# Decays of eight of sixteen scan units written to a PSUM bank in a decoder layer

### What does this kernel compute?

```python
def step(state, xs):
    d_t, B_t, C_t, u_t = xs
    dA = jnp.exp(d_t[..., None] * A)          # the decays
    state = state * dA + (d_t * u_t)[..., None] * B_t[:, None, :]
    y_t = jnp.einsum('ben,bn->be', state, C_t)
    return (state, y_t)
```

### Which lines change?

The decays of units 5, 6, 7, 8, 10, 11, 13 and 15 of a middle stage go to `gen[1]` instead of the SBUF buffers. The late small sums of a middle stage all use `gen[0]`. The order in which ScalarE makes the decays, and the step at which it makes them, change: `RATES` names the step, `MADE` the order. Before unit 5's decays one small activation writes the zeros of the first column. The first stage keeps its order and buffers.

```diff
+MADE = [0, 1, 2, 3, 4, 5, 6, 7, 9, 8, 10, 12, 11, 14, 13, 15]
+BANKED = (5, 6, 7, 8, 10, 11, 13, 15)
+RATES = {1: (3,), 2: (4,), 4: (6,), 5: (7,), 6: (9, 8), 7: (10, 12), 8: (11,), 9: (14, 13), 10: (15,)}
...
+        def gen_at(b, i):
+            return i % 2 if b == 0 or i < G_SC + 8 else 0
+        def decay_of(b, i):
+            return v3(gen[1][:], S) if b > 0 and i in BANKED else decay[:, i % 2]
...
-                need(act, "state_ready", b, max(i - 1, 0))
+                to = decay_of(b, i)
+                if b == 0 or i not in BANKED:
+                    need(act, "state_ready", b, max(i - 1, 0))
+                elif i == BANKED[0]:
+                    need(act, "sc_ready", b, 7)
+                    act.activation(to[:, :, 0:1], mhalf[:].unsqueeze(2), ACT.Copy, scale=0.0)
+                else:
+                    need(act, "state_ready", b, max(k for k in BANKED if k < i) + 1)
                 for n in range(UN):
                     s_ = c * UN + n
-                    act.activation(decay[:, i % 2, n, 1:], delta[:, j, 1:], ACT.Exp, scale=nega[:, j, s_:s_ + 1]
+                    act.activation(to[:, n, 1:], delta[:, j, 1:], ACT.Exp, scale=nega[:, j, s_:s_ + 1]
                                    ).then_inc(sem["decay_ready"], 1)
...
-                        for i in SCANS[n]:
-                            if i + 2 < UNITS:
-                                decays(b, i + 2)
+                        if n == 0:
+                            decays(b, 2)
+                        if n == 4:
+                            decays(b, 5)
+                        for i in RATES.get(n, ()):
+                            decays(b, i)
                         if n == 7:
                             norm_lin(b)
...
-                need(dve, "decay_ready", b, UN * (i + 1))
+                need(dve, "decay_ready", b, UN * (MADE.index(i) + 1))
                 need(dve, "drive_ready", b, i + 1)
                 unit = flat(ring[:, i % RING])
-                dve.tensor_tensor_scan(unit, flat(decay[:, i % 2]), unit, 0.0,
+                dve.tensor_tensor_scan(unit, flat(decay_of(b, i)), unit, 0.0,
                                        ALU.mult, ALU.add).then_inc(sem["state_ready"], 1)
```

More of the change, by code:

```diff
@@ L625, in bank @@
                 need(act, "gen_filled", b, i + 1)
-                return v3(gen[i % 2][:], S)
+                return v3(gen[gen_at(b, i)][:], S)
             def conv_input(b):
@@ L908, in gen_free @@
                 readers = [READ[name] for name in order(b)] + GEN_END
-                if i >= 2:
-                    name, n = readers[i - 2]
+                earlier = [k for k in range(i) if gen_at(b, k) == gen_at(b, i)]
+                if earlier:
+                    name, n = readers[earlier[-1]]
                     need(pe, name, b, n)
-                else:
+                elif b == 1:
                     last = max(k for k in range(len(readers)) if k % 2 == i % 2)
                     need(pe, readers[last][0], b, 0)
+                elif gen_at(b, i) == 0:
+                    need(pe, "zT_ready", b, 0)
+                else:
+                    need(pe, "state_ready", b, 0)
             def xf_free(fb, i):
@@ L930, in gen_bank @@
                 gen_free(b, i)
-                return v3(gen[i % 2][:], n)
+                return v3(gen[gen_at(b, i)][:], n)
             def project(b, name, w):
@@ L1151, in token_z @@
                 need(pe, "r2_ready", b, 1)
-                g = v3(gen[G_Z % 2][:], H)
+                g = v3(gen[gen_at(b, G_Z)][:], H)
                 for t in range(NT):
@@ L1161, in group_mean @@
                 need(pe, "gn_step", b, 5)
-                mm(gen[G_MEAN % 2][:, 0:4], headavg[:], gmv[:].rearrange("p t s -> p (t s)"), start=True, stop=True
+                mm(gen[gen_at(b, G_MEAN)][:, 0:4], headavg[:], gmv[:].rearrange("p t s -> p (t s)"), start=True, stop=True
                    ).then_inc(sem["gen_filled"], 1)
@@ L1168, in group_var @@
                 need(pe, "gn_step", b, 8)
-                mm(gen[G_VAR % 2][:, 0:2], headavg[:], gsq[:], start=True, stop=True).then_inc(sem["gen_filled"], 1)
+                mm(gen[gen_at(b, G_VAR)][:, 0:2], headavg[:], gsq[:], start=True, stop=True).then_inc(sem["gen_filled"], 1)
             def attention_out(b):
@@ L1174, in attention_out @@
                 need(pe, "ro_ready", b, 1)
-                g = v3(gen[G_OUT % 2][:], H)
+                g = v3(gen[gen_at(b, G_OUT)][:], H)
                 for t in range(NT):
@@ L1623, in group_mean @@
                 need(dve, "gen_filled", b, G_MEAN + 1)
-                dve.tensor_tensor(gavg[:], gen[G_MEAN % 2][:, 0:4].rearrange("p (t s) -> p t s", t=2), geps[:],
+                dve.tensor_tensor(gavg[:], gen[gen_at(b, G_MEAN)][:, 0:4].rearrange("p (t s) -> p t s", t=2), geps[:],
                                   ALU.add).then_inc(sem["gn_step"], 1)
@@ L1633, in group_var @@
                 need(dve, "gen_filled", b, G_VAR + 1)
-                dve.tensor_tensor(gvar[:], gen[G_VAR % 2][:, 0:2], gavg[:, :, 1], ALU.add).then_inc(sem["gn_step"], 1)
+                dve.tensor_tensor(gvar[:], gen[gen_at(b, G_VAR)][:, 0:2], gavg[:, :, 1], ALU.add).then_inc(sem["gn_step"], 1)
             def group_scale(b):
```

### What does the profiler show before the change?

How to read it: one execution, slowest core, us unless ns; L and a number is a source line. 1 busy time by engine, 2 the same in 40 slices (tenths; PEclk the granted TensorE clock), 3 DMA queues, 4 the chain that set the end, 5 groups by cost and what they waited for, 6 DMA issues and landing times. The chain is left out here.

```text
span 458.6 us, 6976 instructions
## 1 busy us (share of the span) xinstructions
PE 402.1 (88%) x2488; PEld 330.7 (72%) x2488; DVE 333.2 (73%) x633; ACT 207.9 (45%) x493; POOL 235.4 (51%) x215
## 2 busy tenths in 40 slices
PE   3869776699999899799999898899999996989993
PEld 2645564477679797577789787577798885779992
DVE  4385857728989997878889997689899976542234
ACT  2698774558543323477533333587434322221110
POOL 6068596016884954047857852059848651051121
PEclk9989967789999999999999999999999997899998
DMA  7989200030112111130231210200212000000000
GB/s 235 111 340 319 109 22 1 4 92 24 48 47 91 47 59 24 22 83 16 69 94 47 73 55 0 95 25 23 93 47 91 25 0 1 0 24 2 0 1 24
DMA packets 14963, 28.46 MB, mean 62 GB/s; under 512 B 1864, under 2 KB 5712, under 8 KB 14672
## 3 DMA queue, kind: packets, MB, share of 16 engines
q1 hardware_dynamic: 14016, 24.18, 18.2%
q10 hardware_dynamic: 912, 3.83, 2.1%
HBM read 26.56 MB, written 1.44 MB: 61 GB/s over the span
## 5 line engine op out<-in xcount | busy, mean ns | idle before, releaser
L904 PE MATMUL xf<-am,wsplit 128*128 128x256 f32 x672 | 95.9, 292 | 1.9 <-DVE work L1704 1.3
L904 PEld LDWEIGHTS xf<-am,wsplit 128*128 128x128 f32 x672 | 85.2, 189 | 7.5 <-issue 4.8
L620 ACT ACTIVATE decay<-dt_w,nega 128x255 f32<-128x255 f32 x128 | 57.7, 501 | 63.2 <-DVE ring L1458 56.6
L478 POOL TENSOR_TENSOR ring<-cv,brow 128x512 f32<-128x512 f32 x48 | 74.3, 1566 | 19.4 <-PE acc L904 19.2
L1458 DVE TENSOR_TENSOR_SCAN ring<-decay,ring 128x512 f32<-128x512 f32 x48 | 72.8, 1517 | 0.0
L904 PE MATMUL a2p<-work,wff_sb 128*128 128x256 f32 x224 | 58.7, 384 | 3.7 <-POOL work L589 3.7
L589 POOL TENSOR_TENSOR work<-work,ratioT 128x256 f32<-128x256 f32 x28 | 28.6, 1022 | 62.4 <-DVE work L1704 57.0
L871 ACT ACTIVATE fth<-xf 128x256 f32<-128x256 f32 x56 | 21.0, 375 | 69.5 <-PE xf L904 69.5
L1468 DVE TENSOR_TENSOR ring<-ring,crow 128x512 f32<-128x512 f32 x48 | 49.2, 1026 | 2.4
L904 PE MATMUL acc<-ident,ring 128*128 128x128 f32 x256 | 39.7, 284 | 12.1 <-POOL ring L523 6.3
L904 PE MATMUL xf<-x2s,wsplit 128*128 128x256 f32 x336 | 48.5, 293 | 0.5 <-ACT work L847 0.5
(11 more groups left out here) (210 smaller groups left out, 672.3 us busy)
## 6 DMA issues: line engine op xcount, KB each, us to landing
brow<-bc_dram SPq DMA_DIRECT2D x24, 256.0 KB, 3.3
crow<-bc_dram SPq DMA_DIRECT2D x24, 256.0 KB, 3.2
work<-in_wsp SPq DMA_DIRECT2D x2, 896.0 KB, 7.8
wff_sb<-in_wff SPq DMA_DIRECT2D x2, 896.0 KB, 8.3
am<-bc_dram ACTq DMA_DIRECT2D x1, 1536.0 KB, 10.3
wattn_sb<-in_wattn SPq DMA_DIRECT2D x1, 1280.0 KB, 5.6
xT_sb<-in_xT SPq DMA_DIRECT2D x4, 256.0 KB, 3.8
xn_sb<-in_x SPq DMA_DIRECT2D x4, 256.0 KB, 3.0
```

Of the source, the lines that this page charges most:

```text
L478: pool.tensor_tensor(ring[:, i % RING], du[:, j].unsqueeze(1).broadcast_to([P, UN, S]), brow[:, c % 2], ALU.mult).then_inc(sem["drive_read ...
L620: act.activation(decay[:, i % 2, n, 1:], delta[:, j, 1:], ACT.Exp, scale=nega[:, j, s_:s_ + 1]).then_inc(sem["decay_ready"], 1)
L904: return pe.matmul(o, l, r, skip_group_check=True, **kw)
```

### What were the times without the change?

| what | value |
|---|---|
| time, median of 3 runs | 461.92 us (460.15 to 462.39) |
| the profiled execution's own time | 460.4 us |
| its span, mean granted TensorE clock | 458.6 us, 0.951 |
| busy: PE, DVE, ACT, POOL | 402.1, 333.2, 207.9, 235.4 us |
| one middle stage, 263 to 275 us: PE, DVE, ACT, POOL | 11.36, 11.54, 4.01, 6.74 us of 12 |
| tanh of a step on ACT (`fth<-xf`) | 375 ns mean |

### Faster or slower?

The edit cost 0.92% of the run time.

Over 21 executions of each, the kernel before took 460.13 us and the changed kernel 465.04 us in the median. The ratio is 1.0092, with a 95% interval of 1.0071 to 1.0112: slower by 0.92%, or 4.2 us of 460.13. Six of the 21 changed executions took 472 to 474 us, at a mean granted TensorE clock of 0.934 to 0.937 where the others had 0.947 to 0.955; every ratio here leaves such executions out, and the medians do not. The profiled execution took 465.04 us.

The account below looks back on a forecast made before the run. VectorE was taken to set the pace in a middle stage's main part. Waits of 3.5 us, less 0.4 absorbed and 1.9 saved, gave 1.2 us a stage, 3.6 us for three: 465.5 us, range 458.5 to 471.5.

Parts of the forecast that it names:

- VectorE sets the pace of a middle stage: Main part of a middle stage, 210 to 274 us: VectorE runs almost without a gap; the change helps if VectorE gets shorter.
- The scans of units 5, 10 and 11 get 1.4 us a stage shorter: VectorE's scans of 1.74, 1.76 and 1.51 us fall to about 1.2, saving 0.53 + 0.55 + 0.30 = 1.4 us a stage.
- the 1.9 predicted: Saving a stage: 1.4 us from VectorE's scans plus an estimated 0.5 for GpSimd's own operations getting through.
- Late pairs of decays cost 3.5 us of waits a stage: One bank for eight units, so pairs cannot be made ahead: waits sum to 3.5 us, about 0.4 absorbed at the stage's end.
- Unit 5: Its pair follows the tanh of part 4, so its scan starts near 235.1 instead of 233.64: 1.5 us.
- unit 8: Its pair of decays follows unit 9's: a wait of about 0.5 us.
- the tanh of step 8 behind unit 12's pair: Unit 12's pair waits for scan 10 ahead of the group norm's linear step and the tanh of part 8: about 0.8 us.
- unit 13: Its pair follows unit 14's, which waits for scan 12: 0.2 to 1.3 us, say 0.7.
- Net 1.2 us a stage: Waits less absorption and saving, 3.5 - 0.4 - 1.9 = 1.2 us slower a stage, 3.6 us for three stages.

### Why the total was right and its sum was not

The main cause of the outcome: the changed kernel is 0.92% slower by the ratio, 4.2 us (medians 465.04 and 460.13), mainly because TensorE spends more of its middle stages at the half clock. The profiled executions have 17.1 us of it there, against 10.2 us before. With TensorE's pauses filled by idle matmuls in both kernels, which left no half clock in the middle stages, the changed kernel took 458.2 us and the kernel before 456.85 us, 0.24% apart by their ratios to the kernel before. This is shown for the share as a whole: 3.1 us of 4.2, give or take 1.9. What brings the half clock to one pause and not to another is not shown.

The main part of a stage below is the time from its first scan to VectorE's product of the scan's sum (`acc`) behind step 13; the seam is what follows, up to the next stage's first scan.

- **"VectorE sets the pace of a middle stage."** Half true. VectorE is almost without a gap up to 274 us, and in the changed kernel it has the attention's result 0.64 us earlier within its stage (the difference to before falls from +1.01 us at the first scan to +0.37 us). But the main part ended 0.24 us later (68.83 us against 68.59), since TensorE reached the output projection 1.1 us late. With the group norm's linear step put ahead of unit 12's pair, so that the projection does not wait, a main part at the full clock took 67.81 us. Behind the projection TensorE's work set the end.
- **"The scans of units 5, 10 and 11 get 1.4 us a stage shorter."** They did: 1.74, 1.76 and 1.51 us became 1.22, 1.21 and 1.22. But all scans of the middle stages together went only from 72.8 to 72.1 us, because the collision moved. Unit 9's scan, whose decays stayed in SBUF, now starts behind a GpSimd drive and went from 1.22 to 2.19 us. The relief came out elsewhere: VectorE's multiplies by C fell from 49.2 to 46.8 us and VectorE's whole list from 333.2 to 328.3 us, 1.6 us a stage against the 1.9 predicted. With the same order and the decays in SBUF, VectorE was back at 333.1 us and the kernel took 469.82 us. The Trainium skill, page "SBUF — State Buffer", section "SBUF: two separate sides", says that VectorE with two SBUF inputs and a GpSimd operation that reads SBUF take a shared port pair in turn, the first to start holding it to its end; this trace agrees (1.19 to 1.22 us for every scan with a PSUM input, up to 2.19 us for the rest).
- **"Late pairs of decays cost 3.5 us of waits a stage."** The places were right, the sizes mostly too large. Unit 5 waited 0.93 us (1.5 predicted), unit 8 0.15 (0.5), the tanh of step 8 behind unit 12's pair 1.35 (0.8), unit 13 about 0.1 (0.7). That is 2.5 us in place of 3.5.
- **"Net 1.2 us a stage."** This is the step that failed. Where no half clock fell, the main part of a stage lost 0.24 us, so 0.7 us for three, not 3.6. The pair of filled kernels agrees: 68.76 us a main part against 68.59, and 0.24%, give or take 0.35%, in the times. And even the 0.24 us is not made up as the sum has it: with the group norm's linear step put ahead of unit 12's pair and all else as in the changed kernel, a main part at the full clock was 0.8 us shorter than before. So apart from the late linear step, which the sum did not price, saving and waits come to a gain, where the sum has a loss of 1.2 us.
- **What was missing.** The prediction saw unit 12's pair ahead of the group norm's linear step, but priced only the tanh of step 8, and it had no term for the clock. The linear step went from 253.75 to 257.17 us, the gated product on GpSimd followed, and TensorE stood for 1.83 us ahead of the output projection, right behind a pause of 1.11 us. In the schedule this order costs 1.0 us a stage (68.83 against 67.81 us). In the third middle stage the eight matmuls of the projection then took 3.75 us instead of 1.89 at a granted clock of 0.50, and the main part 71.68 us, 2.85 more than the second's. In the seam behind the second, eight matmuls took 3.46 us instead of 1.99, behind a pause of 2.11 us that the kernel before has too (2.10 us); the stage lost 1.65 us there. From the third stage's main part to the end the changed kernel got 1.27 us back; it has 6.8 us at the half clock there, the kernel before 10.2. The Trainium skill, page "TensorE: Matmul & The Clock Gate", section "Part 1: The HAM clock gate (the "warmup" mystery)", says that the array's clock has a full and a half rate and that recent activity decides between them; the windows of 1.00 and 0.50 agree with the two rates.

So 465.5 us was forecast and 465.04 measured, but most of the 4.2 us has another source than the one forecast. That the two numbers lie so close is luck.

What stays open: with the linear step put ahead of unit 12's pair alone, the kernel took 459.55 us, and with unit 5's pair a step earlier alone, 461.44 us. Either brought nearly all back, though the second left the 1.83 us pause at the projection untouched. It moved VectorE's scan of unit 5 about 1 us forward in the stage, and its profiled execution had no half clock in the middle stages but that at the end of the last, which the kernel before has as well; the executions in its ratio had a mean granted clock of 0.955 in the median, those of the changed kernel 0.947. The first removed the wait for GpSimd, and in its profiled execution (462.03 us) the half clock still came to the projection in two of three stages, behind one pause of 2.1 us. So the half clock does not hang on the 1.83 us pause. A profile shows one execution of each kernel, so how often each pause is answered by the half clock was not measured.

### What carries over to other kernels?

Here a PSUM operand took a two-input VectorE operation out of the way of GpSimd, but a single bank gives up the lead that two buffers had: order the in-order engine that fills it so that no pair waits ahead of work that another engine needs. Follow a delay through every engine behind it, to TensorE, and look at the granted clock of the stretches behind its pauses, old and new; here 0.24 us a stage in the schedule stood beside half-clock stretches that cost 1.65 and 2.85 us. When two kernels differ by less than 1%, fill TensorE's pauses in both to see what the schedule alone is worth.

### What did the runs show of the hardware that was not expected?

- Idle matmuls made both kernels faster: the kernel before went from 460.58 us to 456.85 us (ratio 0.9925) with 4 to 5 us of products of no use in each middle stage.
- The half clock came behind pauses of 1.11 and 1.83 us with 0.66 us of matmuls between them, and, with the linear step put ahead of unit 12's pair, behind one pause of 2.1 us, but not in every stage with the same pauses.
- ScalarE's exponentials into PSUM took 467 ns in the median, into SBUF 496 ns in the same kernel and 497 ns in the kernel before.
